# Turning softmax probabilities by 64x64 fp32 products with the identity in place of 64x128 transposes

**Profile.** The page is one execution under the profiler, slowest core; times in us unless marked ns, Lnnn a source line. Parts: engine busy times, 40 slices in busy tenths (PEclk is TensorE's granted clock), DMA queues, the critical chain, the costliest instruction groups (busy, mean ns, idle before and its releaser), DMA issues.

```text
span 871.5 us, 23252 instructions
## 1 busy us (share of the span) xinstructions
PE 811.0 (93%) x8722; PEld 618.2 (71%) x8722; DVE 606.4 (70%) x1922; ACT 613.0 (70%) x1752; POOL 215.0 (25%) x273
## 2 busy tenths in 40 slices
PE   5877899999999999999999999999999999989886
PEld 2555667687777877678777877678777876768776
DVE  5787855885678756886668857896668766553665
ACT  3556667788578866788578866788578876588633
POOL 3213031112512133212422123212432033100345
PEclk8968999999999999999999999999999999999998
DMA  8410110200131012200121012200131011200110
GB/s 318 155 43 14 62 56 14 80 3 25 38 102 47 18 33 68 92 2 26 38 98 50 2 50 68 93 2 26 38 98 50 2 38 44 92 2 2 38 31 26
DMA packets 32863, 45.32 MB, mean 52 GB/s; under 512 B 3320, under 2 KB 28160, under 8 KB 32528
## 3 DMA queue, kind: packets, MB, share of 16 engines
q1 hardware_dynamic: 29632, 37.53, 12.8%
q0 software_dynamic: 2304, 6.29, 2.3%
q10 hardware_dynamic: 816, 0.00, 0.0%
HBM read 32.52 MB, written 14.97 MB: 54 GB/s over the span
## 4 chain that ended last, share of the span: by engine, by line
PE 76%; DVE 13%; ACT 3%; issue 3%; another core or an unknown queue 2%; DMA 1%; POOL 0%; DVEq 0%; SPq 0%; ACTq 0%; POOLq 0%
PE ps_unit L1118 29%; PE ps_y L1256 11%; PE ps_turned L1318 7%; PE ps_unit L1176 5%; PE ps_scores L1292 5%; PE ps_turned L1340 5%; PE ps_turned L1355 4%; PE ps_unit L1181 3%; PE ps_scores L1301 3%; DVE row_min L1608 1%; ACT probs L1027 1%; DVE xa L1437 1%; DVE h L1449 1%; DVE loT L1625 1%
## 5 line engine op out<-in xcount | busy, mean ns | idle before, releaser
L1027 ACT ACTIVATE probs<-ps_scores,row_min 128x192 f32<-128x192 f32 (+2 forms) x384 | 161.3, 425 | 99.0 <-DVE row_min L1608 52.7
L1037 ACT ACTIVATE probs<-probs,row_inv 128x192 f32<-128x192 f32 (+2 forms) x384 | 155.6, 457 | 0.0
L1608 DVE TENSOR_REDUCE row_min<-ps_scores 128x2 f32<-128x512 f32 (+1 forms) x128 | 78.5, 613 | 48.9 <-PE ps_scores L1301 21.5
L1118 PE MATMUL ps_unit<-xT,wqkv 128*128 128x512 f32 x384 | 105.5, 411 | 4.7 <-ACT late L978 1.4
L1318 PEld LDWEIGHTS ps_turned<-ident,probs 64*128 64x128 f32 x1280 | 56.1, 139 | 75.2 <-issue 68.9
L1318 PE MATMUL ps_turned<-ident,probs 64*128 64x64 f32 x1280 | 81.4, 238 | 20.7 <-DVE loT L1625 11.9
L1256 PE MATMUL ps_y<-wprojT,hid_parts 128*128 128x256 f32 x720 | 99.2, 287 | 0.0
L1256 PEld LDWEIGHTS ps_y<-wprojT,hid_parts 128*128 128x128 f32 x720 | 91.2, 189 | 11.0 <-issue 4.9
L1118 PE MATMUL ps_unit<-h_parts,wfcT 128*128 128x512 f32 x336 | 92.1, 406 | 1.5 <-DVE h_parts L1527 0.8
L1118 PEld LDWEIGHTS ps_unit<-xT,wqkv 128*128 128x128 f32 x384 | 69.2, 190 | 30.0 <-issue 10.6
L1048 ACT ACTIVATE probsT<-ps_turned 128x384 f32<-128x384 f32 x128 | 62.0, 484 | 28.6 <-PE ps_turned L1345 27.7
(11 more groups left out here) (197 smaller groups left out, 1614.2 us busy)
## 6 DMA issues: line engine op xcount, KB each, us to landing
xa<-in_L_attn_x SPq DMA_DIRECT2D x8, 512.0 KB, 4.1
normed_rows<-hn SPq DMA_DIRECT2D x8, 512.0 KB, 2.9
lx<-in_L_attn_x SPq DMA_DIRECT2D x8, 512.0 KB, 3.9
out_x<-spikes SPq DMA_DIRECT2D x15, 256.0 KB, 2.2
hn<-routed_out SPq DMA_DIRECT2D x7, 512.0 KB, 4.1
routed_out<-zero_rows SPq DMA_DIRECT2D x14, 256.0 KB, 4.1
full<-mod_rows SPq DMA_DIRECT2D x7, 256.0 KB, 4.3
gate_a<-mod_rows SPq DMA_DIRECT2D x8, 128.0 KB, 4.0
```

Of the source, the lines that this page charges most:

```text
L1027: ins = act.activation(probs[:, probs_buffer(n), probs_columns(s, part)], ps_scores[:, part, lo:hi], ACT.Exp, bias=row_min[:, n % 3, part: ...
L1037: ins = act.activation(rows, rows, ACT.Identity, scale=row_inv[:, n % 3, part:part + 1])
L1118: ins = pe.matmul(ps, w(wi, k, w_cols), a(ai, k, a_cols), start=(n == 0), stop=(n == 3 * KD - 1))
L1608: ins = dve.tensor_reduce(row_min[:, n % 3, :], ps_scores[:, :, lo:hi], AX.X, ALU.min)
```

**Starting point.**

| what | before |
| --- | --- |
| time, median of 3 runs | 866.68 us |
| the profiled execution, its span | 871.5 us |
| PE busy (share of the span), instructions | 811.0 us (93%), 8722 |
| PE weight loads busy, instructions | 618.2 us (71%), 8722 |
| VectorE busy | 606.4 us (70%) |
| ScalarE busy | 613.0 us (70%) |
| turn matmuls, L1318, busy, count | 81.4 us, 1280 |

**Computes.**

```python
# light: each window of 64 queries sees 3 windows of 64 keys, 8 heads of 64
sim = jnp.einsum('bhnid,bhnjd->bhnij', qw * scale, kk)
attn = jax.nn.softmax(sim, axis=-1)
lo = jnp.einsum('bhnij,bhnjd->bhnid', attn, vv)
...
# heavy: 256 routed queries see 256 routed keys
hsim = jnp.einsum('bhid,bhjd->bhij', hq * scale, hk)
hattn = jax.nn.softmax(hsim, axis=-1)
ho = jnp.einsum('bhij,bhjd->bhid', hattn, hv)
```

**Change tried.** Each transpose of a 64x128 piece of the probabilities becomes two ordinary fp32 matmuls with the identity, each of a 64x64 block, with its own half of the output partitions. The blocks lie in four tiles of the array (two of rows, two of columns). What is written, where, and the semaphores stay the same.

```diff
                     for c in range(2):
                         run = (i - 1) % 3 if s < LIGHT else i ^ 2 * c
                         rows = slice(c * W, (c + 1) * W)
-                        ins = pe.transpose(ps_pT[:, c, i * W:(i + 1) * W],
-                                           probs[rows, probs_buffer(n), run * P:(run + 1) * P], ident[rows, rows])
+                        for g in range(2):
+                            ins = pe.matmul(ps_pT[g * W:(g + 1) * W, c, i * W:(i + 1) * W],
+                                            probs[rows, probs_buffer(n), run * P + g * W:run * P + (g + 1) * W],
+                                            ident[rows, rows], start=True, stop=True)
                 ins.then_inc(pT_ready, 1)
```

**Predicted.** TensorE was taken to bound the kernel where the change acts. Light turns stay, 64 heavy turns grow by 0.05 us, so 866.7 + 3 = about 870 us, 8 times in 10 between 855 and 892 us.

**Effect.** New time over old: 1.0063, so slower.

The kernel after takes 871.41 us (median of four runs, 870.24 to 872.21), the kernel before 866.78 us. The ratio is 1.0063 with a 95% interval of 1.0046 to 1.008: slower by 0.6%, or 5.5 us of 866.8 (4.0 to 6.9 us). One of the four runs of before, 911.29 us, was in a slower state; the ratio leaves it out, so it is not the quotient of the two medians.

A forecast was written before the change was run, and what follows sets the result against it.

The forecast's parts named there:

- That TensorE bounds the kernel around the turn: At the turn: TensorE carries 76% of the chain of waits, the turning line alone 7% of the span.
- The first step that failed: Ahead of a turn's loads: one shape change per slot disappears, its pause already inside today's turns of 0.33 and 0.39 us.
- The second step that failed: In the turn: records at 0.014 us keep light turns at 0.33 us, heavy ones grow by 0.05 us, 3 us in all.
- The rival for a slower kernel: In the turn: weight loads, not streaming, pace small products, 20 us more, 887 us; slower by over 2% had 0.23.
- That ScalarE and VectorE add nothing: Beside the turn: both engines get the same data at nearly the same moment, so nothing is added for them.

**Why the prediction was right or wrong.**

The kernel works in 128 light and 64 heavy slots; in each, the turn turns a slot's probabilities and attend, right behind it, multiplies turned probabilities with the values. A light turn has six transposes before and 24 records of fp32 products after, a heavy one eight and 32. All times of turns and attends below are what they hold of the chain of waits.

The main cause of the outcome: the change swaps a pause for streaming, and the two are nearly equal. With turns and attends in one tile shape, TensorE no longer pauses between them: attend, whose code is unchanged, goes from 0.38 to 0.22 us and from 0.60 to 0.44 us, 192 x 0.16 = 31 us saved. In return the fp32 products make a light turn 0.51 - 0.33 = 0.18 us longer and a heavy one 0.62 - 0.39 = 0.23 us, 128 x 0.18 + 64 x 0.23 = 38 us. The difference is 7 us by the slots, 4.5 us between the spans of two profiles (864.6 us in a second profile of before, 869.1 us after), and 5.5 us in the timed runs (4.0 to 6.9). That the pause goes with the change of shape is shown by order alone: with two pieces of each turn transposed in the 64x128 shape ahead of the 64x64 products the kernel took 885.77 us. With the same instructions, but the two transposes behind the first eight records of products, a turn has one more change of shape; the kernel took 911.12 us, and a heavy turn 0.88 in place of 0.72 us.

The Trainium skill, "TensorEngine Tiling (Array Packing)", section "Key Properties", says that switching the tiling mode, unlike switching the tile, drains TensorE. The traces agree: records that alternate among the four 64x64 tiles start 0.006 or 0.007 us apart, while one change of shape costs about 0.16 us.

Point by point:

- That TensorE bounds the kernel around the turn held. It has 75% of the chain after, too, and of the 7 us by which the slots grew, 5.5 us (4.0 to 6.9) came through in the timed runs.
- The forecast of 870 us was met by 871.4 us, but two of its steps failed and cancelled each other: the number was met by luck.
- The first step that failed: from a pause of 0.33 us ahead of a turn's weight loads the prediction concluded that the vanishing change of shape had its pause "already inside the 0.33 and 0.39 us of today", that is, inside the turn. The pause inside the turn is the one ahead of it, from the 128x128 units, and it stayed. The one that vanished lay in the attend behind the turn, 0.38 to 0.22 us and 0.60 to 0.44 us. Putting the wide shape back with fp32 products, no transposes, brought attend back to 0.38 and 0.60 us. So a gain of 31 us was left out of the sum.
- The second step that failed: the new turns were priced by records alone, 24 x 0.014 = 0.33 us for a light one and 32 x 0.014 = 0.44 us for a heavy one, 3 us more in all; they measured 0.51 and 0.62 us, 38 us more. The price of a record was right; it is (0.62 - 0.51) / 8 = 0.014 us. It had been read from records that follow others of the same shape, where no pause is due, while a turn follows a unit of another shape: 0.51 - 24 x 0.014 and 0.62 - 32 x 0.014 both leave about 0.17 us. So a pause of the same size, 192 x 0.17 = 33 us, was left out on the side of the costs as well.
- The rival for a slower kernel, that weight loads pace a long run of small products (0.017 us a record, 887 us), did not come true, though the turns grew by more than it priced (to 0.51 and 0.62 us against its 0.41 and 0.54): the pause ahead of them makes the difference, and the shorter attends, which it lacked too, gave 31 us back. Records cost 0.014 us in runs of 24 and 32 as in a run of 8, and with half of the blocks left out, so that half the records and loads were issued, a heavy turn and its attend took the same 1.06 us and the kernel, in one run, 868.35 us.
- That ScalarE and VectorE add nothing held. With the turned data ready only 0.2 us later and attend done at about the same moment, no new wait of TensorE appears; the largest group of waits ahead of the turn, for VectorE's copy of the attention output, is 11.6 us after and 11.4 us in the second profile of before (span 864.6 us; the first one, of 871.5 us, holds late starts of ScalarE and VectorE that the second lacks, which is why its span exceeds the 869.1 us of after).

Why the products cost what they do: with one fp32 product per 64x128 piece, in the wide shape of before, a product took 0.115 us of the chain where a transpose took 0.03 us, and that kernel ran for 956.24 us. The Trainium skill, "TensorE: Matmul & The Clock Gate", section "Terms", gives the transpose mode as four times faster for fp32; 0.115 / 0.03 = 3.8 agrees. In the traces this ratio has two parts: a product has two records where a transpose has one, and in the wide shape a tile's records follow every 0.112 us, as the next weight load begins about 0.056 us after a product starts, where its transposes follow every 0.062 us. In the 64x64 shape the next load of a tile begins 0.002 or 0.003 us after a product starts, and the four tiles together take four records every 0.058 us. A piece is four records, so it costs 0.058 us, half of the wide product and still twice the transpose. The pause that the common shape removes pays for most of that, 31 of 38 us.

**What to carry to other kernels.**

Count the changes of tile shape per stage before counting instructions: here each cost about 0.16 us of TensorE, as much as 11 small fp32 records, and its time is listed under the group that comes behind the change. A price per record read from the middle of a run has to be completed by the price of entering the run. And where two profiles contradict the timed runs, look for a wait that only one execution has before explaining the difference.

**What the runs showed of the hardware that was not expected.**

- Order alone costs: the same instructions took 885.77 us with the two transposes ahead of a turn's products and 911.12 us with them in the middle, by one more change of tile shape per turn.
- In the 64x128 shape fp32 products did not hide their weight loads: a tile loaded and streamed in turn, 0.112 us a record, where 64x64 tiles loaded while they streamed, 0.058 us a record, with as many columns streamed.
- Halving the records and the tiles in use left a turn's time unchanged: a 64x64 product beside three others is as cheap as one beside a single other.
- In one profiled execution of before, ScalarE and VectorE were released 3.6 and 2.9 us late once in each of six batches, by something that the trace calls remote, and a second profile of the same kernel has no such release. What it was stays open.
